# Cross-attention scores computed a second time with keys on the partitions, and the masked copies moved off ScalarE, in a decoder layer on one core

## The chip, the cores and the metric

One Trainium2 chip, one of its cores. The metric is the device time of one execution in microseconds (us), the median of several runs. Engines are named as in the profile: PE is TensorE (matmuls; PEld its weight loads), DVE is VectorE, ACT is ScalarE, POOL is GpSimd, SP is SyncE, which issues most DMAs. SBUF is the on-chip memory of 128 partitions, PSUM the eight banks of 128x512 float32 that matmuls write.

## The reference

A decoder layer on `x` and a context, both (32, 128, 128) in float32: 32 batches of 128 tokens, width 128. Three parts, each followed by adding to `x` and a layer norm without weights:

```
Q, K, V, G = heads(x@Wq), heads(x@Wk), heads(x@Wv), swish(x@Wg + bg)
ret = ((Q K^T / sqrt(8)) * decay[h, t, s]) V        # retention, 16 heads of 8
x = norm(x + (layernorm(ret) * gamma + beta) * G @ Wo + bo)

q, k, v = heads(x@q_w.T + q_b), heads(ctx@k_w.T + k_b), heads(ctx@v_w.T + v_b)
x = norm(x + softmax(q k^T / sqrt(8)) v @ o_w.T + o_b)   # cross-attention

rl = x@router_w.T + router_b + 0.1 * language_weights(x)
x = norm(x + sum over the top 2 of 8 experts of gate * (gelu(x w1 + b1) w2 + b2))
```

The change is in the scores of the two attentions, above all in the softmax of the second.

## The kernel before

The kernel is written with explicit queues: each engine has its own list of instructions, in the order in which the code emits them, and waits for counters (semaphores) that others raise. No scheduler moves anything.

**Stages.** First a loop of 38 steps over the 32 batches, in which a step `i` works on up to seven batches at once: batch `b0 = i` gets its projections, `b1 = i-1` its retention scores and gates, `b2` retention values, `b3` the cross projections and cross scores, `b4` the softmax, `b5` cross values, `b6` the router. Every fourth step also routes four batches (`n1`, `n2` in the code: language weights, top 2, positions by a matmul, `rank`). Then 71 tiles of 128 tokens sorted by expert go through the experts, and at the end both expert outputs are added and normed. Only the first stage is touched.

**Scores.** Heads have 8 channels, so four heads share 32 partitions. `scores` (L516) makes four matmuls, one for each quarter of 32 partitions: `kT` or `qxT` holds one operand for all 128 channels, `qg` or `kxg` the other in four copies (g = 0 to 3), each masked to one head per quarter. So one matmul writes a bank with four heads of 128x128. Retention: ScalarE copies `kT` and makes `qg` in four pieces (L779, L790), VectorE multiplies three banks with the decay into `p_ret` (L1034), ScalarE and POOL do the fourth (L855, L1416).

**Cross softmax.** The scores stand with queries on the partitions: VectorE takes the maxima of a bank's four heads (L1038, `mx`) and subtracts them (L1044, `s_sub`); TensorE transposes the four banks in 16 transposes (L530) into banks `T0` and `T1`, so that keys stand on the partitions; ScalarE takes exp into `p_exp` (L775); TensorE multiplies with the values (L537, together with a column of ones for the sum), `back` turns the result (L543), VectorE divides (L1118). The masked keys `kxg` come from ScalarE in four pieces with their bias (L783).

**What sets the order.** In a step TensorE's list is: values of b2 and b5, back, transposes of x1n and of the router rows (L578, L582), transposes of bank 0 of the softmax, back of b5, projections (L598 to L612), retention scores, transposes of the tails (L624, L627), softmax banks 1 and 2, output projections (L635, L637), softmax bank 3, cross scores, projections Wq and Wk (L654, L655). ScalarE's list begins with `kT`, half of `qg`, x1n, oT_ret, the other half of `qg`, row_buf. POOL's list starts only when the first eight batches of `x` have landed. PSUM is full: banks 0 to 3 hold scores, 4 and 5 are `T0` and `T1`, 6 and 7 hold the projections.

## Time and profile before

| | |
|---|---|
| median of 3 runs | 579.55 us (577.76 to 580.4) |
| profiled execution | 579.16 us |
| its span | 577.4 us, 18134 instructions |
| busy over the span | PE 89%, PEld 71%, DVE 76%, ACT 73%, POOL 55% |
| the loop over batches | up to about 400 us; experts to about 550 us |

The profile is of one execution. [...] A float32 matmul has two records, a float32 transpose one.

### The profile page before, as it was taken

How to read it: one execution, taken by the hardware profiler on the slowest of the kernel's cores; microseconds unless marked ns; L12 is line 12 of the kernel's file. 1: busy time of each engine (PE TensorE's matmuls, PEld its weight loads, DVE VectorE, ACT ScalarE, POOL GpSimd, SP SyncE). 2: the span in 40 equal slices, each digit the busy share in tenths (PEclk: the TensorE clock that was granted, in tenths of full speed). 3: DMA queues.
4: the chain of work that ended last, by engine and by line, in shares of the span. 5: the costliest groups of instructions: out<-in, count | busy, mean ns of one | idle time of the engine just before them, and what ended most of it. 6: DMA issues, size and time to landing. Idle time of an engine off the chain costs nothing. (4 is left out here: it accounts for less than half of the span.)

```text
span 577.4 us, 18134 instructions
## 1 busy us (share of the span) xinstructions
PE 514.4 (89%) x5391; PEld 409.1 (71%) x5392; DVE 438.9 (76%) x1470; ACT 421.1 (73%) x1288; POOL 317.9 (55%) x497
## 2 busy tenths in 40 slices
PE   3689999989989989989989987766789999999984
PEld 2446777767767767767767765545689999999931
DVE  2548898998998998998998999664546565665425
ACT  2358999889889889889889887654636565655516
POOL 0534444446656656656656655314777787777700
PEclk9959999999999999999999999885899999999998
DMA  7354000000010010010010000011222222222174
GB/s 235 116 193 165 12 20 10 16 16 20 28 33 19 28 32 19 27 32 22 23 37 20 27 23 17 20 31 46 85 70 73 62 70 71 62 69 66 44 255 182
DMA packets 30953, 34.58 MB, mean 60 GB/s; under 512 B 5608, under 2 KB 24300, under 8 KB 30496
## 3 DMA queue, kind: packets, MB, share of 16 engines
q1 hardware_dynamic: 26496, 25.07, 14.4%
q0 software_dynamic: 4384, 8.60, 4.4%
q8 instruction: 38, 0.62, 0.5%
q14 instruction: 35, 0.29, 0.2%
HBM read 22.49 MB, written 11.61 MB: 59 GB/s over the span
## 5 line engine op out<-in xcount | busy, mean ns | idle before, releaser
L896 ACT ACTIVATE hT<-bank,w_cur 128x128 f32<-128x128 f32 x284 | 80.8, 373 | 58.0 <-PE bank L667 57.9
L1437 POOL DMA_INDIRECT y_by_token<-y_sb,y_ids x71 | 76.4, 1077 | 20.3 <-issue 16.4
L1044 DVE TENSOR_TENSOR y_all<-bank,mx 128x512 f32<-128x512 f32 x128 | 86.9, 680 | 0.0
L1038 DVE TENSOR_REDUCE mx<-bank 128x4 f32<-128x512 f32 x128 | 82.4, 682 | 5.7 <-PE bank L520 5.6
L667 PE MATMUL bank<-xtT,w_cur 128*128 128x128 f32 x568 | 79.9, 287 | 4.1 <-DVE xtT L1249 3.9
L667 PEld LDWEIGHTS bank<-xtT,w_cur 128*128 128x128 f32 x568 | 73.1, 201 | 4.7 <-DVE xtT L1249 4.1
L775 ACT ACTIVATE y_all<-bank 128x512 f32<-128x512 f32 x128 | 74.7, 624 | 2.1 <-PE bank L530 2.1
L676 PE MATMUL bank<-w_sb,hT 128*128 x568 | 75.4, 277 | 0.3 <-ACT hT L896 0.3
L530 PE MATMUL bank<-ident_sb,y_all 128*128 128x128 f32 x512 | 73.6, 277 | 0.2
L1034 DVE TENSOR_TENSOR y_all<-bank,y_all 128x512 f32<-128x512 f32 x96 | 61.8, 683 | 15.6 <-PE bank L520 15.6
L1379 POOL DMA_INDIRECT rows_by_expert<-row_buf,dest x64 | 63.7, 995 | 17.2 <-issue 15.8
L676 PEld LDWEIGHTS bank<-w_sb,hT 128*128 128x128 f32 x568 | 69.5, 193 | 1.0 <-issue 0.9
L537 PE MATMUL bank<-y_all,values_pad 128*32 128x128 f32 x2048 | 64.7, 278 | 2.6 <-DVE count_bf L1265 2.5
L1416 POOL TENSOR_TENSOR y_all<-ret_raw,y_all 128x512 f32<-128x512 f32 x32 | 41.1, 1284 | 44.0 <-ACT ret_raw L855 44.0
L537 PEld LDWEIGHTS bank<-y_all,values_pad 128*32 128x32 f32 x2048 | 55.0, 111 | 9.1 <-issue 3.9
L530 PEld LDWEIGHTS bank<-ident_sb,y_all 128*128 128x128 f32 x512 | 57.8, 142 | 1.3 <-issue 0.5
L783 ACT ACTIVATE kxg<-bank,cols_sb 128x128 f32<-128x128 f32 x128 | 48.0, 461 | 0.0
L1399 POOL TENSOR_TENSOR ret_m<-ret_n,gate_mul 128x128 f32<-128x128 f32 x32 | 14.6, 457 | 59.1 <-DVE ret_n L1087 59.1
L779 ACT ACTIVATE qg<-bank,cols_sb 128x128 f32<-128x128 f32 x128 | 39.5, 365 | 0.0
L520 PE MATMUL bank<-qg,kT 32*128 32x512 f32 x256 | 39.2, 684 | 0.0
L520 PE MATMUL bank<-kxg,qxT 32*128 32x512 f32 x256 | 37.4, 655 | 1.1 <-DVE y_all L1034 0.5
L1309 DVE TENSOR_TENSOR y_raw<-bank,w_cur 128x128 f32<-128x128 f32 x71 | 20.7, 291 | 23.1 <-PE bank L676 16.2
(158 smaller groups left out, 1074.8 us busy)
## 6 DMA issues: line engine op xcount, KB each, us to landing
xt<-rows_by_expert SPq DMA_DIRECT2D x71, 65.0 KB, 1.8
y_all<-y_by_token SPq DMA_DIRECT2D x16, 256.0 KB, 5.7
w1b_sb<-in_w1b SPq DMA_DIRECT2D x1, 2576.0 KB, 9.0
xT<-in_x_T SPq DMA_DIRECT2D x32, 64.0 KB, 1.9
ctxT<-in_ctx_T SPq DMA_DIRECT2D x32, 64.0 KB, 2.6
w_sb<-in_w SPq DMA_DIRECT2D x1, 2048.0 KB, 7.9
out<-y_all SPq DMA_DIRECT2D x8, 256.0 KB, 2.2
x_all<-in_x SPq DMA_DIRECT2D x1, 1536.0 KB, 6.6
```

Source lines behind the costliest of these rows:

```text
L520: mm(SC[j][:], k[rows_j, :], q[rows_j, :, :].rearrange("p g s -> p (g s)"), start=True, stop=True).then_inc(done, 1)
L530: last = nc.tensor.transpose(ST[u][:, g * S:(g + 1) * S], s_sub[:, u, g * S:(g + 1) * S], ident_sb[:])
L537: last = mm(dst[32 * g:32 * g + 32, j * S:(j + 1) * S], v[:, G * j + g, :], p[:, j, g * S:(g + 1) * S], start=True, stop=True)
L667: last = mm(UP[r % USLOT][:, c * TILE:(c + 1) * TILE], w1_cur[r][:, c * 128:(c + 1) * 128], xtT[r % HSLOT][:], start=True, stop=True)
L676: last = mm(DOWN[r % 2][:, 0:D], hT[r % HSLOT][:, c, :], w2_sb[:, bass.ds(e, 1), c, :].rearrange("p e d -> p (e d)"), start=(c == 0), stop ...
L775: act.activation(p_exp[:, u, :], ST[u][:], ACT.Exp, scale=SCALE).then_inc(x_exp, 1)
L896: act.activation(hT[r % HSLOT][:, c, :], UP[r % USLOT][:, c * TILE:(c + 1) * TILE], ACT.Gelu, bias=w1_cur[r][:, F + c:F + c + 1]).then_inc ...
L1034: v.tensor_tensor(p_ret[:, j, :], SC[j][:], decay_sb[:, j, :], ALU.mult).then_inc(ret_masked, 1)
L1038: v.tensor_reduce(mx[:, G * j:G * j + G], SC[j][:].rearrange("p (g s) -> p g s", g=G), AX.X, ALU.max).then_inc(x_max, 1)
L1044: v.tensor_tensor(s_sub[:, j, :].rearrange("p (g s) -> p g s", g=G), SC[j][:].rearrange("p (g s) -> p g s", g=G), mx[:, G * j:G * j + G].u ...
L1379: g.indirect_dma_start(rows_by_expert[:, :], bass.IndirectOffsetOnAxis(ap=dest[n % 3][:, r, k:k + 1], axis=0), row_buf[n % 3][:, r, k, :], ...
L1437: g.indirect_dma_start(y_rows, bass.IndirectOffsetOnAxis(ap=y_ids[r][:, 0:1], axis=0), y_sb[r][:], None, bounds_check=NOWHERE - 1, oob_is_ ...
```

## The change

1. The cross scores are computed twice. The first time is as before, and VectorE takes the maxima from it (`mx`, now four columns of 32 for each quarter of the heads). The second time (`scores_by_key`) keys and queries change places, so that the scores come out with keys on the partitions, directly in `T0` and `T1`; the transposes, the subtraction on VectorE and `s_sub` go.
2. The maxima are subtracted by TensorE: VectorE splits each float32 maximum in three bfloat16 parts (`max_part`, two small subtractions), one bfloat16 matmul with an identity turns them, ScalarE copies them (`mxT`), and 16 bfloat16 matmuls with a matrix of -1 and 0 (`minus`) add their negative to the second scores.
3. The masked keys `kxg` are made by VectorE in one instruction, twice buffered, from the key projection, which now stands in `T1`. The masked queries `qg` are made by POOL in one instruction from a copy `qk_sb`, which ScalarE takes of queries and keys at once.
4. The order in all lists is changed with it: exp of banks 2 and 3 comes at the end of a step, and the small routing instructions of VectorE stand in other places.

The core of the diff (waits on the renamed counters, tile declarations and moved blocks without another content are left out):

```diff
+            def maxima_trans(b4, b3):
+                wait(pe, x_exp, 4 * upto(b4 - 1))
+                if on(b4):
+                    wait(pe, mx_parts, (PARTS - 1) * (b4 + 1))
+                if on(b3):
+                    wait(pe, ld_ctxT[b3 % 2], 16 * (b3 // 2 + 1))
+                    last = mm(T1[:, S:2 * S], W["k_w"], ctxT[b3 % 2][:], start=True, stop=True)
+                if on(b4):
+                    last = mm(T1[:, 0:S], mx_bf, ident_bf[:], start=True, stop=True)
+                last.then_inc(keys_maxima, 1)
+            def scores_by_key(b, pair, b5):
+                if pair == 0:
+                    wait(pe, mxT_ready, b + 1)
+                    wait(pe, kx_ready, upto(b + 1))
+                    wait(pe, x_tail_ready, upto(b5))
+                else:
+                    wait(pe, x_exp, 4 * b + 2)
+                for g in range(G):
+                    for j in (2 * pair, 2 * pair + 1):
+                        rows_j = slice(32 * j, 32 * j + 32)
+                        mm(ST[j][:, g * S:(g + 1) * S], kxg[b % 2][rows_j, g, :], qxT[b % 2][rows_j, :],
+                           start=(g == 0), stop=False)
+                for g in range(G):
+                    for j in (2 * pair, 2 * pair + 1):
+                        rows_j = slice(32 * j, 32 * j + 32)
+                        last = mm(ST[j][:, g * S:(g + 1) * S], minus[rows_j, g, :], mxT[rows_j, :],
+                                  start=False, stop=(g == G - 1))
+                        if g == G - 1:
+                            last.then_inc(x_keys, 1)
...
-            pe.wait_ge(pads_ready, 9)
+            pe.wait_ge(pads_ready, 12)
...
+                    wait(act, proj_qk, b1 + 1)
+                    wait(act, ret_scores, 4 * b1)
+                    act.activation(qk_sb[:].rearrange("p k s -> p (k s)"), MB[:, 0:2 * S], ACT.Copy).then_inc(qk_ready, 1)
...
+                if on(b4):
+                    wait(act, keys_maxima, b4 + 2)
+                    wait(act, x_keys, 4 * b4)
+                    act.activation(mxT[:], T1[:, 0:S], ACT.Copy).then_inc(mxT_ready, 1)
...
+                def max_part(k):
+                    if k == 0:
+                        wait(dve, x_max, 4 * (b4 + 1))
+                    else:
+                        wait(dve, mx_parts, (PARTS - 1) * b4 + k)
+                    v.tensor_tensor(mx[:, :, G * (k + 1):G * (k + 2)], mx[:, :, G * k:G * (k + 1)],
+                                    mx_top[:, :, G * k:G * (k + 1)], ALU.subtract).then_inc(mx_parts, 1)
...
+                if on(b3):
+                    wait(dve, keys_maxima, b3 + 1)
+                    wait(dve, mxT_ready, b4 + 1)
+                    wait(dve, x_keys, 4 * (b3 - 1))
+                    v.scalar_tensor_tensor(kxg[b3 % 2][:], T1[:, S:2 * S].unsqueeze(1).to_broadcast([D, G, S]),
+                                           cols_sb[:, COL_KB:COL_KB + 1], mask_cols.unsqueeze(2).to_broadcast([D, G, S]),
+                                           ALU.add, ALU.mult).then_inc(kx_ready, 1)
...
+                if on(b1):
+                    wait(pool, qk_ready, b1 + 1)
+                    wait(pool, ret_scores, 4 * b1)
+                    g.tensor_tensor(qg[:], qk_sb[:, 0:1, :].to_broadcast([D, G, S]),
+                                    mask_cols.unsqueeze(2).to_broadcast([D, G, S]), ALU.mult).then_inc(qg_ready, 1)
```

TensorE's list in a step of the full loop, from the retention scores (qg) to the projections of the next batch (xT), before (L530 are the transposes of the softmax, the second L520 the cross scores):

```order
L520 MATMUL bank<-qg,kT 128x512 x4
L624 MATMUL bank<-ident_sb,tail 128x128
L627 MATMUL bank<-ident_sb,tail 128x128
L530 MATMUL bank<-ident_sb,y_all 128x128 x8
L635 MATMUL bank<-w_sb,tailT 128x128
L637 MATMUL bank<-w_sb,tailT 128x128
L530 MATMUL bank<-ident_sb,y_all 128x128 x4
L520 MATMUL bank<-kxg,qxT 128x512 x4
L654 MATMUL bank<-xT,w_sb 128x128
```

and now (L563 are the second scores, L568 the maxima; L656 is the projection q_w, which stood ahead of the retention scores):

```order
L536 MATMUL bank<-qg,qk_sb 128x512 x4
L656 MATMUL bank<-x1T,w_sb 128x128
L663 MATMUL bank<-ident_sb,tail 128x128
L666 MATMUL bank<-ident_sb,tail 128x128
L563 MATMUL bank<-qxT,kxg 128x128 x8
L568 MATMUL bank<-mxT,minus 128x128 x8
L673 MATMUL bank<-w_sb,tailT 128x128
L675 MATMUL bank<-w_sb,tailT 128x128
L536 MATMUL bank<-kxg,qxT 128x512 x4
```

The first pair of quarters stands between the tails and the output projections, where eight transposes stood; the second pair (again x8 and x8) follows the cross scores directly, ahead of the next projections.

VectorE's list in the same step, before, from the maxima to the decays (L1044 are the subtractions):

```order
L1038 TENSOR_REDUCE mx<-bank 128x4 x2
L1062 SCALAR_TENSOR_TENSOR res_shift<-res_mv,res_rstd 128x2
L1044 TENSOR_TENSOR y_all<-bank,mx 128x512
...
L1071 BN_STATS ret_stats<-bank 128x6
L1076 BN_AGGR ret_mv<-ret_stats 128x2
...
L1083 RECIPROCAL den_r<-bank 128x16
L1087 TENSOR_SCALAR ret_n<-bank,ret_mv,ret_rstd 128x128
...
L1102 TENSOR_TENSOR values_pad<-bank,rows_sb 128x32x8
L1108 TENSOR_TENSOR gl<-bank,rows_sb 128x140
L1118 TENSOR_TENSOR tail<-bank,den_r 128x128
L1034 TENSOR_TENSOR y_all<-bank,y_all 128x512 x3
```

(the three other subtractions stand between the maxima, behind L1076 and behind L1087), and now:

```order
L1068 TENSOR_REDUCE mx<-bank 128x4 x2
L1092 SCALAR_TENSOR_TENSOR res_shift<-res_mv,res_rstd 128x2
...
L1076 TENSOR_TENSOR mx<-mx 128x4x4 x2
L1101 BN_STATS ret_stats<-bank 128x6
L1106 BN_AGGR ret_mv<-ret_stats 128x2
L1111 RECIPROCAL den_r<-bank 128x16
L1115 TENSOR_SCALAR ret_n<-bank,ret_mv,ret_rstd 128x128
L1121 TENSOR_TENSOR tail<-bank,den_r 128x128
L1127 SCALAR_TENSOR_TENSOR kxg<-bank,cols_sb 128x512
L1140 TENSOR_TENSOR values_pad<-bank,rows_sb 128x32x8
L1146 TENSOR_TENSOR gl<-bank,rows_sb 128x140
L1063 TENSOR_TENSOR y_all<-bank,y_all 128x512 x3
```

The four subtractions are replaced by two small ones behind the maxima and by the masked keys; the division of the tail stands ahead of the keys.

POOL's list at its start, before (L1390 adds `bo` to the first batches of `x`):

```order
L1390 TENSOR_TENSOR x_all<-x_all,rows_sb 128x128 x2
L1406 TENSOR_TENSOR gate_s<-gate_r,gl 128x128
L1409 TENSOR_TENSOR gate_mul<-gate_s,rows_sb 128x128
L1410 TENSOR_TENSOR gate_add<-gate_s,rows_sb 128x128
L1416 TENSOR_TENSOR y_all<-ret_raw,y_all 128x512
```

and now:

```order
L1426 TENSOR_TENSOR x_all<-x_all,rows_sb 128x128
L1423 TENSOR_TENSOR qg<-qk_sb,cols_sb 128x512
L1439 TENSOR_TENSOR y_all<-ret_raw,y_all 128x512
L1451 TENSOR_TENSOR gate_s<-gate_r,gl 128x128
L1454 TENSOR_TENSOR gate_mul<-gate_s,rows_sb 128x128
L1455 TENSOR_TENSOR gate_add<-gate_s,rows_sb 128x128
```

The masked queries of the first batch, which ScalarE made before, now stand behind POOL's first addition to `x`, and the fourth bank of the decay ahead of the gates.

## Rows read from the trace of the kernel before

**Rows 1.** The page's first part: busy us (share of the span) and instructions.
```profile
PE 514.4 (89%) x5391; PEld 409.1 (71%) x5392; DVE 438.9 (76%) x1470; ACT 421.1 (73%) x1288; POOL 317.9 (55%) x497
```

**Rows 2.** Busy us by stretch: PE, PEld, DVE, ACT, POOL, PE's clock, DMA.
```profile
60.00:340.00 280.00, 269.04 (x3359) 202.81 (x3358) 267.38 (x842) 255.16 (x768) 158.62 (x272) 1.00 0.08 23
```

**Rows 3.** Timeline of PE, a plain step: start, duration, engine, line, operation [idle before].
```profile
223.27 1.96 PE L537 MATMUL bank<-y_all,values_pad 128*32 128x128 f32 x64
...
225.66 0.33 PE L578 MATMUL bank<-ident_sb,x1n 128*128 128x128 f32 x1
226.15 0.33 PE L582 MATMUL bank<-ident_sb,row_buf 128*128 128x128 f32 x1 [0.16 <-ACT row_buf L808]
226.31 0.60 PE L530 MATMUL bank<-ident_sb,y_all 128*128 128x128 f32 x4
...
228.30 0.39 PE L612 MATMUL bank<-x1T,w_sb 128*128 128x128 f32 x2
228.62 1.14 PE L520 MATMUL bank<-qg,kT 32*128 32x512 f32 x8
...
229.85 0.27 PE L627 MATMUL bank<-ident_sb,tail 128*128 128x128 f32 x1
229.96 1.04 PE L530 MATMUL bank<-ident_sb,y_all 128*128 128x128 f32 x8
...
233.66 1.96 PE L537 MATMUL bank<-y_all,values_pad 128*32 128x128 f32 x64
```

**Rows 4.** Timeline of all engines, the same step: VectorE's decays.
```profile
229.84 1.89 DVE L1034 TENSOR_TENSOR y_all<-bank,y_all 128x512 f32<-128x512 f32 x3 [0.61 <-PE bank L520]
```

**Rows 5.** Timeline of all engines, a routing step.
```profile
200.72 1.95 PE L537 MATMUL bank<-y_all,values_pad 128*32 128x128 f32 x64
...
205.72 0.19 PE L550 MATMUL bank<-hot_sum,count_bf 128*128 128x40 bf16 x1
...
205.75 0.24 PE L552 MATMUL bank<-hot_sum,count_bf 128*128 128x32 bf16 x4
...
205.85 0.47 PE L604 MATMUL bank<-w_sb,ctxT 128*128 128x128 f32 x2
...
210.12 1.28 POOL L1416 TENSOR_TENSOR y_all<-ret_raw,y_all 128x512 f32<-128x512 f32 x1 [1.56 <-ACT ret_raw L855]
210.29 1.14 DVE L1014 TENSOR_TENSOR row_buf<-g_exp,row_buf 128x4 f32<-128x4 f32 x1
...
211.94 0.30 PEld L654 LDWEIGHTS bank<-xT,w_sb 128*128 128x128 f32 x2 [1.21 <-DVE res L1151]
...
212.59 1.96 PE L537 MATMUL bank<-y_all,values_pad 128*32 128x128 f32 x64
```

**Rows 6.** Groups by line: shapes, count, busy us, mean ns, idle before.
```profile
L1044 DVE TENSOR_TENSOR y_all<-bank,mx 128x512 f32<-128x512 f32 x128 | 86.9, 680 | 0.0
...
L783 ACT ACTIVATE kxg<-bank,cols_sb 128x128 f32<-128x128 f32 x128 | 48.0, 461 | 0.0
L1416 POOL TENSOR_TENSOR y_all<-ret_raw,y_all 128x512 f32<-128x512 f32 x32 | 41.1, 1284 | 44.0 <-ACT ret_raw L855 44.0
...
L779 ACT ACTIVATE qg<-bank,cols_sb 128x128 f32<-128x128 f32 x128 | 39.5, 365 | 0.0
L520 PE MATMUL bank<-qg,kT 32*128 32x512 f32 x256 | 39.2, 684 | 0.0
```

**Rows 7.** Timeline of DVE near the end of the loop.
```profile
383.01 0.17 DVE L1014 TENSOR_TENSOR row_buf<-g_exp,row_buf 128x4 f32<-128x4 f32 x1
```

**Rows 8.** Timeline of PE: a values stint of one batch alone.
```profile
364.54 1.08 PE L537 MATMUL bank<-y_all,values_pad 128*32 128x128 f32 x32
```

**Rows 9.** Timeline of all engines, the start of the program.
```profile
12.83 2.09 PE L520 MATMUL bank<-qg,kT 32*128 32x512 f32 x8
...
14.47 0.85 POOL L1390 TENSOR_TENSOR x_all<-x_all,rows_sb 128x128 f32<-128x128 f32 x2 [13.91 <-DMA x_all<-in_x]
...
18.61 1.94 PE L537 MATMUL bank<-y_all,values_pad 128*32 128x128 f32 x32 [2.53 <-DVE count_bf L1265]
```

More of the change, by code:

```diff
@@ L139, in decoder_layer @@
         x2T = sb("x2T", [D, S])
-        qxT = sb("qxT", [D, S])
-        kxg = sb("kxg", [D, G, S])
-        mx = sb("mx", [S, H])
+        qxT = [sb(f"qxT{k}", [D, S]) for k in range(2)]
+        kxg = [sb(f"kxg{k}", [D, G, S]) for k in range(2)]
+        mx = sb("mx", [S, J, 32])
+        mx_bf = mx[:].rearrange("p j c -> p (j c)").bitcast(BF16).rearrange("p (c h) -> p c h", h=2)[:, :, 1]
+        mx_top = mx_bf.rearrange("p (j c) -> p j c", j=J)
+        mxT = sb("mxT", [128, S], BF16)
+        ident_bf = sb("ident_bf", [128, 128], BF16)
+        minus = sb("minus", [128, G, S], BF16)
         oT_x = sb("oT_x", [128, J * S])
@@ L574, in step @@
                 if on(b3) or on(b6):
-                    wait(pe, qk_ready, 5 * upto(b1))
+                    wait(pe, qk_ready, upto(b1))
                     if on(b3):
@@ L644, in step @@
                     wait(pe, ret_raw_ready, upto(b1))
-                    wait(pe, qx_ready, 5 * (b3 + 1))
-                    scores(qxT, kxg, x_scores)
+                    wait(pe, qx_ready, b3 + 1)
+                    wait(pe, kx_ready, b3 + 1)
+                    scores(qxT[b3 % 2], kxg[b3 % 2], x_scores)
+                if on(b4):
+                    scores_by_key(b4, 1, b5)
                 if on(b0):
@@ L1114, in step @@
                     language_rec(n1)
-                if on(b5):
-                    wait(dve, den_ready, b5 + 1)
-                    wait(dve, tail_trans, tails(i - 1))
-                    v.tensor_tensor(tail[:, 1, :].rearrange("p (h d) -> p h d", d=DH), heads(T0[:], 0, DH),
-                                    den_r[:].unsqueeze(2).to_broadcast([S, H, DH]), ALU.mult).then_inc(x_tail_ready, 1)
-                if n2 is not None:
-                    hot_positions(n2)
                 if n1 is not None:
@@ L1141, in step @@
                     second_gates(n2)
-                if n1 is not None:
-                    top_values(n1)
                 for k, b, ready in halves:
@@ L1157, in step @@
                     v.bn_aggr(res_mv[:, k, :], res_stats[:, k, :]).then_inc(res_mv_ready, 1)
+                if n1 is not None:
+                    top_values(n1)
                 if n1 is not None:
```

193 lines of the change are left out of this document (87 added, 106 removed).

## The prediction

> **What bounds the kernel now.** The page's busy times come first [rows 1]: PE 89%, DVE 76%, ACT 73%, POOL 55%. A share over 577 us mixes stages, so next the busy times by stretch [rows 2]: from 60 to 340 us, where the loop over batches runs full, PE is busy 269.0 of 280 us, DVE 267.4, ACT 255.2, POOL 158.6, at the full granted clock (1.00). The expert stage after 400 us is not touched by the change. Two engines at 95% don't tell which one sets the step, so third the timeline of TensorE in one plain step [rows 3]. The values products (L537) start at 223.27 and again at 233.66: a plain step takes 10.39. Between them the starts follow one another nearly without a hole: four transposes take 0.60 and eight 1.04, so one costs (1.04 - 0.60) / 4 = 0.11, and most rows stand 0.11 a pass behind the last. The holes are few: L582 starts 0.49 behind L578, where 0.11 would do, since it waits for ScalarE's row_buf (0.38 lost). In the same step VectorE waits 0.61 us for the scores [rows 4]. So in a plain step TensorE is last, and VectorE has a little room. Every fourth step carries the routing of four batches; it takes 11.87 and the next 10.68 [rows 5], that is 11.87 + 10.68 - 2 x 10.39 = 1.77 more than two plain ones, and there TensorE waits 1.21 for VectorE's res. So VectorE binds one step in four, TensorE three.
>
> **The change, part by part.** All prices are per step.
>
> VectorE loses four subtractions (L1044, 0.68 each by [rows 6]; in a row such instructions follow one another every 0.60, as the three decays in 1.89 show [rows 4]), and gains the masked keys in one instruction on 512 columns out of PSUM, like L1044 (0.68), and two small ones on 16 columns, estimated at 0.17 each from the 4-column L1014 when nothing stands beside it [rows 7]. Net about 2.4 - 0.6 - 0.3 = 1.5 off. ScalarE loses four kxg (0.46 each), four qg (0.37 each, [rows 6]) and kT, nine pieces, and gains two copies, of 256 and of 128 columns: some 2.5 off. POOL gains one 128x512 product, 1.28 by L1416 [rows 6]; with it 158.6 us of 280 become 158.6 + 26 x 1.28 = 192, so it stays free. None of this shortens a plain step by itself, since TensorE is last there.
>
> TensorE loses 16 transposes: 16 x 0.11 = 1.76. It gains the second scores: 16 matmuls in float32 on 32 rows, each of two passes (the records of L520 are two per matmul, [rows 6]: 256 for 128 calls). How much can run side by side is shown by the values products: 64 passes last 1.96, 32 last 1.08 [rows 3, 8], so 32 more cost 0.88, which is eight times 0.11 for four quarters of the array at once; L520 shows the same for quarters by rows (eight passes of 512 columns in 1.14, not 8 x 0.44). The new code alternates two row quarters, so its 32 passes make 16 rounds of 0.11 = 1.76. **The transposes are replaced at their own price**, and what comes on top is the loss:
> - 16 bfloat16 matmuls for the maxima, 8 rounds of two. No row has a 128-column bfloat16 pass. From below the rank products, five of up to 40 columns: they start at 205.72 and L604 follows at 205.85 [rows 5], 0.03 each; from above a float32 pass, 0.11. I take 0.06, nearer the row of the same type: 0.48 (bounds 0.24 and 0.88).
> - The transpose of the maxima, one such pass: 0.06 (0.03 to 0.11). k_w only moves ahead; its price is unchanged.
> - A second stint in quarters. From L612 (228.30) to L627 (229.85) are 1.55 us [rows 3]; 2 x 0.11 for L612, 2 x 4 x 0.11 for the scores and 0.11 for L624 are 1.21, so going into quarters and out again costs 0.34. Pair 0 stands between full-array matmuls (tail transposes and Wo): 0.34 more. Pair 1 stands right behind the cross scores, also in quarters by rows; two values stints of one shape, which join at the price of their passes, say that this costs nothing (upper bound 0.34).
> - Given back: the wait of L582, since ScalarE has no qg groups ahead of row_buf any more: about 0.30 of the 0.38, and 0.05 of small waits. Bounds 0 and 0.45.
>
> Sum for a plain step: 0.48 + 0.06 + 0.34 - 0.35 = +0.53, thus 10.92 (bounds: 0.24 + 0.03 - 0.45 = -0.18, and 0.88 + 0.11 + 0.68 - 0 = +1.67).
>
> On the free joint of pair 1 a rule speaks: the Trainium skill, TensorEngine Tiling (Array Packing), Key Properties, says that a change of the tiling mode drains the array while a change of tile within a mode does not. The trace agrees with its first half (0.34); by its second half pair 1 is free as assumed, and without it every step would be 0.34 longer, some 9 us in all; no run here shows it yet.
>
> What hides the rest: the maxima and their parts are ready about 4 x 0.60 + 2 x 0.17 = 2.7 us after VectorE begins them, right behind the cross scores; TensorE gets to them only after pair 1 (1.1), the qk products (four passes, 0.44), the values (1.96) and six transposes (0.66 and the waits), some 4.2 us, so more than 1 us stays. The masked keys wait for the copy of the maxima; by the same count they end about 1 us ahead of pair 0, behind the scores (1.14) and the tails. The decays then start as the scores land. If that cover went, each 0.1 us late at pair 0 is 0.1 us a step.
>
> Routing steps: VectorE's work there falls by 1.5, so of the 1.77 I leave 0.40 (0.2 for the rank products on TensorE, 0.2 for VectorE being late with gl behind them): -1.37 in four. But in the step ahead of it four small instructions of the language weights (0.17 each at best, [rows 7], 0.7) stand ahead of the decays; now the wait of 0.61 covers them, then the decays start late and only what room there is before the cross scores covers them; I put +0.30 (bounds 0 and 0.7). Four steps: 4 x 0.53 - 1.37 + 0.30 = +1.05. The mean step is now (2 x 10.39 + 11.87 + 10.68) / 4 = 10.83, so the stretch from 60 to 340 holds 26, and one before and one after it look the same: 28 steps, 7 x 1.05 = **+7.4**.
>
> The start: the first masked queries move from ScalarE to POOL, whose queue stands until x_all has landed and adds bo first: 14.47 + 0.43 + 1.28 = 16.2, where the scores now start at 12.83 [rows 9]. Decays, the copies and the first values products (18.61, which wait for the last copy) follow them: **+3.4**, and two casts (ident_bf, minus) join that chain, 0.5 more; I count 3.4, as some of it may hide (bounds 0 and 4).
>
> The end: in the last cross step no retention work runs beside; there the four subtractions (2.4) leave a chain of waits, and the parts and the pairs join it (0.3 and, against the transposes, about 1): **-1** (bounds -2.5 and +1).
>
> Sum: 7.4 + 3.4 - 1 = +9.8 on the profiled execution's 579.16: 589. The median of the runs shown is 579.55, 0.4 above it, which changes nothing at this size.
>
> **Rivals.**
> (a) Faster: TensorE's rounds are cheaper than I price them (0.24 for the maxima, no charge for the second stint), so that a plain step becomes 10.39 + 0.24 + 0.03 - 0.35 = 10.31, and the routing steps win 1.37. Four steps: -0.32 - 1.37 + 0.30 = -1.4, times 7 is -9.8, with start and end 579.16 - 9.8 + 2.4 = 572. For it: VectorE and ScalarE do become free. Against: the 0.34 is read straight off the rows, and without it taken away a plain step stays above 10.39. Chance 0.14.
> (b) That the gain of the routing steps just pays for the rest (a plain step of +0.2): four steps 0.80 - 1.37 + 0.30 = -0.27, in all -1.9, with start and end 579.16 - 1.9 + 2.4 = 579.7. Chance 0.11.
> (c) Slower still, by a new wait: the parts of the maxima read two operands in SBUF. L1014 is such an instruction: 0.17 alone, 1.14 beside POOL's L1416, ending with it [rows 5, 7]. If the parts meet POOL's new 1.28 us product or its gates, up to 1.28 is added where 1 us is free, and the copy, the keys and pair 0 come late: 0.3 to 0.5 a step, 28 x 0.4 = 11 more, 600. Against: by my count they end before the queries are copied. Chance 0.16.
> The Trainium skill, SBUF — State Buffer, Who interferes with whom, says that a VectorE instruction with two SBUF inputs and a GpSimd instruction that reads SBUF exclude each other for the whole instruction. The trace agrees (1.14 against 0.17); by this rule (c) is the case as soon as the two meet.
> (d) Two row quarters don't run side by side: 16 rounds more, +1.76 a step, 28 x 1.76 = 49, 638. L520's four quarters speak against it. Chance 0.03.
>
> **How the numbers follow.** Forecast 0.56 (own range 583 to 597: the unknown 0.24 to 0.88 of the maxima is -0.24 to +0.40 a step, -7 to +11, which I narrow to two thirds). What this kernel can tell from no change is about 0.5%, 3 us. Slower: 0.56 + 0.16 + 0.03 = 0.75; same 0.11; faster 0.14. The range for eight in ten goes from 577, which leaves out most of (a), to 603, which takes in (c).
>
> **What would show it.** A plain step of 10.8 to 11.1 with TensorE's pairs at 1.1 to 1.2 each; VectorE and ScalarE waiting on TensorE in every step; first values products near 22; routing steps within 0.5 of plain ones. A plain step under 10.4 makes the forecast wrong, and so does a pair of over 1.5 or a wait of the maxima's transpose for VectorE.

## The result and the profile after

The changed kernel takes 590.79 us (median of four runs, 589.34 to 593.46) against 579.43 of the kernel before (four runs, 577.76 to 580.40): ratio 1.0204, 95% interval 1.0161 to 1.0248. It is slower by about 2%, as forecast (589). Whether the sum came about as it was worked out is another question, and the profile answers it term by term. The profiled execution is the longest of the four, 593.46 us with a span of 591.6, so the spans differ by 14.2 us where the medians differ by 11.4.

The page's first part (busy us, share of the span, instructions), to be held against [rows 1]:

```profile
PE 539.0 (91%) x6447; PEld 438.6 (74%) x6448; DVE 408.9 (69%) x1441; ACT 357.1 (60%) x1064; POOL 348.6 (59%) x529
```

and the busy time from 60 to 340 us (PE, PEld, DVE, ACT, POOL, then PE's clock, DMA share, GB/s), to be held against [rows 2]:

```profile
60.00:340.00 280.00, 277.39 (x4116) 217.22 (x4114) 234.99 (x783) 196.34 (x565) 178.43 (x288) 1.00 0.09 24
```

VectorE fell from 267.4 to 235.0 of 280 us, ScalarE from 255.2 to 196.3, POOL rose from 158.6 to 178.4; TensorE rose from 269.0 to 277.4. Before, three engines were almost full; now one is, TensorE, with 277.4 of 280 us.

The 35 values products (L537 before, L576 after) cut both traces into stretches that can be subtracted:

| stretch, us | before | after | difference | forecast |
|---|---|---|---|---|
| up to the 1st values products | 18.61 | 20.34 | +1.73 | +3.4 |
| 1st to 4th | 32.96 | 29.06 | -3.90 | 0 |
| 4th to 31st, 27 steps | 291.10 | 300.83 | +9.73 | +7.4 (28 steps) |
| 31st to 35th | 44.64 | 48.97 | +4.33 | -1 |
| from there to the end (expert stage) | 190.1 | 192.4 | +2.3 | 0 |

**A plain step** of TensorE after the change, its timeline (start, duration, operation, count of passes), answers [rows 3]:

```profile
216.20 2.00 PE L576 MATMUL bank<-y_all,values_pad 128*32 128x128 f32 x64
...
218.62 0.27 PE L617 MATMUL bank<-ident_sb,x1n 128*128 128x128 f32 x1
218.76 0.33 PE L621 MATMUL bank<-ident_sb,row_buf 128*128 128x128 f32 x1
218.92 0.40 PE L546 MATMUL bank<-ctxT,w_sb 128*128 128x128 f32 x2
...
220.63 1.14 PE L536 MATMUL bank<-qg,qk_sb 32*128 32x512 f32 x8
221.70 0.49 PE L656 MATMUL bank<-x1T,w_sb 128*128 128x128 f32 x2
...
222.13 0.27 PE L666 MATMUL bank<-ident_sb,tail 128*128 128x128 f32 x1
222.34 1.16 PE L563 MATMUL bank<-qxT,kxg 32*128 32x128 f32 x16
223.33 0.39 PE L568 MATMUL bank<-mxT,minus 32*128 32x128 bf16 x8
223.65 0.49 PE L673 MATMUL bank<-w_sb,tailT 128*128 128x128 f32 x2
...
224.29 1.14 PE L536 MATMUL bank<-kxg,qxT 32*128 32x512 f32 x8
225.27 1.06 PE L563 MATMUL bank<-qxT,kxg 32*128 32x128 f32 x16
226.16 0.39 PE L568 MATMUL bank<-mxT,minus 32*128 32x128 bf16 x8
226.48 0.49 PE L692 MATMUL bank<-xT,w_sb 128*128 128x128 f32 x2
...
227.12 1.63 PE L576 MATMUL bank<-y_all,values_pad 128*32 128x128 f32 x52
```

From 216.20 to 227.12 are 10.92 us, the forecast's number, and no row of TensorE in it shows a wait. Records of neighbours overlap, so work is priced by the distance between starts. Pair 0 (L563 and L568) lies between L666 and L673: 223.65 - 222.13 - 0.11 for L666 itself = 1.41. Pair 1 follows the cross scores: 226.48 - 224.29 = 2.19; scores alone take 221.70 - 220.63 = 1.07 in the same step, so it costs 1.12. Together 2.53 in place of 1.76 for 16 transposes.

**The long step**, one in four (204.27 to 216.20, 11.93), beside the plain one that follows it; timeline of VectorE, POOL and TensorE:

```profile
206.51 1.20 DVE L1076 TENSOR_TENSOR mx<-mx 128x16 f32<-128x16 f32 x2
206.65 1.04 POOL L1423 TENSOR_TENSOR qg<-qk_sb,cols_sb 128x512 f32<-128x512 f32 x1 [0.22 <-ACT qk_sb L830]
207.10 0.33 PE L621 MATMUL bank<-ident_sb,row_buf 128*128 128x128 f32 x1
207.81 0.46 PE L546 MATMUL bank<-ctxT,w_sb 128*128 128x128 f32 x2 [0.38 <-issue]
...
218.01 0.38 DVE L1076 TENSOR_TENSOR mx<-mx 128x16 f32<-128x16 f32 x2
218.31 1.03 POOL L1423 TENSOR_TENSOR qg<-qk_sb,cols_sb 128x512 f32<-128x512 f32 x1
```

The two small instructions that make the parts of the maxima last 0.38 us in the plain step and 1.20 in the long one, where they begin just as POOL's masked queries do and end with them (207.71 and 207.69). L546, which waits for the parts, starts 0.71 behind L621 there and 0.16 in the plain step: 0.55 of the 1.0 by which the step is long. With their usual 0.38 the parts would have ended at 206.89, ahead of L621, so the meeting is enough to make this wait. It is the forecast's rival (c), but in one step of four.

### The profile page after: what moved, and what is told of

Same layout as the page of the kernel before. It is cut to its first block and busy times, and to the rows that moved or that the text cites. A ratio compares the mean times of both kernels' runs of the same rounds, so it can differ in the third digit from the quotient of the medians.

```text
span 591.6 us, 20124 instructions
## 1 busy us (share of the span) xinstructions
PE 539.0 (91%) x6447; PEld 438.6 (74%) x6448; DVE 408.9 (69%) x1441; ACT 357.1 (60%) x1064; POOL 348.6 (59%) x529
## 5 line engine op out<-in xcount | busy, mean ns | idle before, releaser
L814 ACT ACTIVATE y_all<-bank 128x512 f32<-128x512 f32 x128 | 69.4, 594 | 28.5 <-PE bank L568 28.4
L563 PEld LDWEIGHTS bank<-qxT,kxg 32*128 32x128 f32 x1024 | 67.0, 192 | 21.6 <-ACT y_all L814 11.8
L714 PE MATMUL bank<-w_sb,hT 128*128 x568 | 77.4, 282 | 0.5 <-ACT hT L925 0.5
L1414 POOL DMA_INDIRECT rows_by_expert<-row_buf,dest x64 | 63.8, 996 | 23.6 <-issue 14.2
L563 PE MATMUL bank<-qxT,kxg 32*128 32x128 f32 x1024 | 73.7, 283 | 0.5 <-ACT y_all L814 0.5
L714 PEld LDWEIGHTS bank<-w_sb,hT 128*128 128x128 f32 x568 | 71.4, 198 | 1.0 <-issue 0.9
L576 PE MATMUL bank<-y_all,values_pad 128*32 128x128 f32 x2048 | 66.2, 281 | 4.5 <-ACT y_all L814 2.5
L576 PEld LDWEIGHTS bank<-y_all,values_pad 128*32 128x32 f32 x2048 | 55.2, 112 | 10.4 <-ACT y_all L814 3.2
L864 ACT ACTIVATE qxT<-bank,cols_sb 128x128 f32<-128x128 f32 x32 | 11.8, 368 | 63.1 <-PE bank L656 63.1
L1423 POOL TENSOR_TENSOR qg<-qk_sb,cols_sb 128x512 f32<-128x512 f32 x32 | 33.2, 1039 | 19.4 <-ACT qk_sb L830 17.7
L536 PE MATMUL bank<-qg,qk_sb 32*128 32x512 f32 x256 | 38.1, 665 | 3.1 <-POOL qg L1423 3.1
L536 PE MATMUL bank<-kxg,qxT 32*128 32x512 f32 x256 | 37.4, 655 | 0.6 <-DVE y_all L1063 0.6
L1489 POOL TENSOR_TENSOR y_sb<-y_raw,xt 128x128 f32<-128x128 f32 x68 | 27.7, 407 | 12.7 <-DVE y_raw L1344 11.3
L1277 DVE CAST y_ids<-xt 128x1 int32<-128x1 f32 x71 | 10.8, 152 | 35.2 <-issue 30.3
```

The lines of the kernel that those rows point to most:

```text
L536: mm(SC[j][:], k[rows_j, :], q[rows_j, :, :].rearrange("p g s -> p (g s)"), start=True, stop=True).then_inc(done, 1)
L563: mm(ST[j][:, g * S:(g + 1) * S], kxg[b % 2][rows_j, g, :], qxT[b % 2][rows_j, :], start=(g == 0), stop=False)
L576: last = mm(dst[32 * g:32 * g + 32, j * S:(j + 1) * S], v[:, G * j + g, :], p[:, j, g * S:(g + 1) * S], start=True, stop=True)
L714: last = mm(DOWN[r % 2][:, 0:D], hT[r % HSLOT][:, c, :], w2_sb[:, bass.ds(e, 1), c, :].rearrange("p e d -> p (e d)"), start=(c == 0), stop ...
L814: act.activation(p_exp[:, u, :], ST[u][:], ACT.Exp, scale=SCALE).then_inc(x_exp, 1)
L1414: g.indirect_dma_start(rows_by_expert[:, :], bass.IndirectOffsetOnAxis(ap=dest[n % 3][:, r, k:k + 1], axis=0), row_buf[n % 3][:, r, k, :], ...
```

## The experiments

All twelve, with the whole time against the kernel before, and the stretches as above from one profile each (in us). Each ratio is to executions of the kernel before that were timed along with that run; their medians are 578.27 to 579.96. The loop (4th to 31st) repeats: the changed kernel was profiled twice, 300.83 and 300.87.

| run | whole, ratio to before [95%] | 1st values at | loop | 31st to 35th |
|---|---|---|---|---|
| before | 579.43 | 18.61 | 291.10 | 44.64 |
| changed | 590.79, 1.0204 [1.0161, 1.0248] | 20.34 | 300.83 | 48.97 |
| e1, no subtraction | 586.93, 1.0139 [1.0088, 1.0190] | 20.13 | 293.48 | 47.44 |
| e2, one part | 586.95, 1.0162 [1.0086, 1.0238] | 20.45 | 297.78 | 44.26 |
| e3, queries on POOL alone | 581.65, 1.0061 [1.0024, 1.0097] | 19.30 | 291.35 | 45.45 |
| e4, pair 0 early | 596.77, 1.0323 [1.0247, 1.0399] | 20.32 | 302.30 | 47.52 |
| e5, before reordered | 582.73, 1.0066 [1.0028, 1.0104] | 17.08 | 293.70 | 45.76 |
| e6, e3 reordered | 581.94, 1.0057 [1.0024, 1.0091] | 19.79 | 291.00 | 44.38 |
| e7, keys on VectorE alone | 578.89, 1.0025 [0.9991, 1.0058] | 17.49 | 292.63 | 43.37 |
| e8, changed, trimmed | 587.09, 1.0179 [1.0122, 1.0236] | 17.68 | 297.95 | 47.58 |
| e9, before, hole filled | 579.46, 0.9995 [0.9964, 1.0025] | 17.57 | 291.49 | 44.77 |
| e10, half of e9 | 579.64, 1.0007 [0.9976, 1.0038] | 17.46 | 291.24 | 45.18 |
| e11, changed again | 592.96, 1.0215 [1.0146, 1.0283] | 20.17 | 300.87 | 50.60 |
| e12, e6 trimmed | 581.49, 1.0036 [0.9999, 1.0072] | 17.52 | 293.79 | 46.32 |

### What the new work costs

**e1**, the changed kernel without the bfloat16 products:

```
-                        last = mm(ST[j][:, g * S:(g + 1) * S], minus[rows_j, g, :], mxT[rows_j, :],
-                                  start=False, stop=(g == G - 1))
```

> The changed kernel without the 16 bfloat16 matmuls per batch that subtract the maxima (the scores go to the exponential unsubtracted; everything else, the maxima's transpose and copy included, stays). Theory A, TensorE's own passes set the plain step: these are 8 rounds of 0.06 us, so the plain step falls from 10.92 to about 10.44, and the whole by about 28 x 0.48 = 13 us, to 577 to 579. Rival B, a chain over VectorE or ScalarE (copy of the maxima, keys, exponentials) holds the step and TensorE only looks full: the step stays within 0.1 us of 10.92 and the whole within 3 us of 590.8.

The values products of the step behind a long one, then pair 0 in a plain step, on TensorE:

```profile
214.47 1.08 PE L571 MATMUL bank<-y_all,values_pad 128*32 128x128 f32 x32 [0.30 <-ACT y_all L809]
...
219.69 1.16 PE L563 MATMUL bank<-qxT,kxg 32*128 32x128 f32 x16
220.78 0.49 PE L668 MATMUL bank<-w_sb,tailT 128*128 128x128 f32 x2
```

A pair now takes 1.09 from L563 to the next product where it took 223.65 - 222.34 = 1.31: 0.22 for four rounds, 0.055 a round, and plain steps are 10.48 and 10.58. So in the plain step A holds and B falls. But four steps became only 0.90 shorter (43.78 against 44.68 from the 23rd to the 27th values products), not 1.9: the long step stays at 11.82, since it is VectorE and ScalarE that are late there, and the step behind it at 10.91, since the values then wait for the exponentials of pair 1, which the rounds had covered. The loop fell by 7.35, the whole by some 4, not by 13: in the other steps the engines that B names do hold part of the time.

**e2**, one part of the maxima:

```
-PARTS = 3
+PARTS = 1
...
-                    wait(pe, mx_parts, (PARTS - 1) * (b4 + 1))
+                    wait(pe, x_max, 4 * (b4 + 1))
...
-                    max_part(0)
-                    max_part(1)
```

> The changed kernel with only one bfloat16 part of the maxima: the two small VectorE instructions that make the other parts are gone; TensorE does the same matmuls. (The subtracted number is then the maximum cut to bfloat16, the same for all keys of a row.) Theory A, the long step in four (11.92) is long because these two meet POOL's masked queries (1.20 us instead of 0.38) and the maxima's transpose waits for them: the long step falls to 11.1, plain steps stay 10.92, the whole falls by about 7 x 0.8 = 5.6 us, to 585. Rival B, the long step is held by the rest of VectorE's routing work: it stays above 11.7, and the whole falls by at most 1 us.

The long step on TensorE:

```profile
206.90 0.33 PE L621 MATMUL bank<-ident_sb,row_buf 128*128 128x128 f32 x1
207.06 0.40 PE L546 MATMUL bank<-ctxT,w_sb 128*128 128x128 f32 x2
```

L546 is back at 0.16 behind L621; the long step is 11.38, plain steps 10.92. The cause is A's; its size is 0.55, not 0.8, and the loop is 3.05 shorter. The remaining 0.46 reads in the rows as VectorE late with res_shift, and the rank products on TensorE; no run takes these away.

**e4**, pair 0 in one stint with the retention scores:

```
                     scores(qk_sb[:, 1, :], qg, ret_scores)
+                if on(b4):
+                    scores_by_key(b4, 0, b5)
...
                     last.then_inc(tail_trans, 1)
-                if on(b4):
-                    scores_by_key(b4, 0, b5)
+                if on(b3):
+                    wait(pe, ret_n_ready, upto(b2))
+                    mm(MA[:, 0:S], W["q_w"], x1T[:], start=True, stop=True).then_inc(proj_x, 1)
```

> The changed kernel with pair 0 of the second scores directly behind the retention scores, so that both are one stint in quarters of the array, then the tail transposes, q_w and the output products; ScalarE's copies in the same order. Theory A, the second stint costs 0.29 us a step (1.41 for pair 0 against 1.12 for pair 1 in the trace): TensorE's own work falls to 10.63 a step, but the copy of the tails, about 0.6 us, loses pair 0 as its cover and only q_w (0.33) stands beside it, so the plain step comes to 10.8 to 10.9 and the whole to 586 to 590. Rival B, the joint costs nothing and 1.41 is something else: 10.92 plus the uncovered copy, 11.2, the whole 597 to 600.

A plain step on TensorE (L661 and L664 are the tails, L668 is q_w, L672 the product that needs ScalarE's copy of the tails):

```profile
234.67 1.14 PE L536 MATMUL bank<-qg,qk_sb 32*128 32x512 f32 x8
235.63 1.06 PE L563 MATMUL bank<-qxT,kxg 32*128 32x128 f32 x16
...
236.84 0.33 PE L661 MATMUL bank<-ident_sb,tail 128*128 128x128 f32 x1
...
237.12 0.39 PE L668 MATMUL bank<-x1T,w_sb 128*128 128x128 f32 x2
237.75 0.49 PE L672 MATMUL bank<-w_sb,tailT 128*128 128x128 f32 x2 [0.25 <-ACT tailT L866]
```

Scores and pair 0 take 236.84 - 234.67 = 2.17; with 1.07 for the scores pair 0 costs 1.10, where it cost 1.41. A second stint in quarters is worth 0.31 us (the forecast had 0.34), and a pair that follows in the same mode costs its passes. The Trainium skill says so in TensorEngine Tiling (Array Packing), Key Properties: a change of the tiling mode drains the array, a change of tile does not. This trace agrees. The step is no shorter for it (10.99): L672 now stands 0.63 behind q_w, about 0.4 more than two passes, because the copy of the tails lost its cover. B's 11.2 fell, but so did A's 10.8 to 10.9; of the whole, 597, the loop explains 1.5 us over the changed kernel. The profiled execution took 594.66, only 1.2 more than that of the changed kernel (593.46); what made two others of the four take 599 and 601 is not known, as they were not profiled.

### The parts alone, and what held the kernel before

**e3**, the kernel before with the masked queries on POOL:

```
-                        act.activation(qg[:, g, :], MB[:, 0:S], ACT.Copy, scale=mask_cols[:, g:g + 1]).then_inc(qk_ready, 1)
+                    g.tensor_tensor(qg[:], qk_sb[:, 0:1, :].to_broadcast([D, G, S]),
+                                    mask_cols.unsqueeze(2).to_broadcast([D, G, S]), ALU.mult).then_inc(qg_ready, 1)
```

> The kernel before with one part of the change alone: the masked queries made by POOL from one ScalarE copy of queries and keys, POOL's order as in the changed kernel; the four masked keys stay on ScalarE, the subtraction on VectorE, the transposes on TensorE. Theory A, ScalarE's queue is what held TensorE at the transpose of row_buf: that wait (0.38) goes, the plain step falls from 10.39 to about 10.05, and with the first values products 1.7 us later the whole comes to 570 to 573. Rival B, VectorE (267 of 280 us busy) takes over at once: plain steps of 10.3 to 10.4, the whole 577 to 580. Rival C, the queries of POOL come too late for the scores in every step: plain steps over 10.5, the whole over 582.

A plain step (L579 is x1n, L583 row_buf, L612 k_w; VectorE's L1082 is ret_n, for which k_w waits):

```profile
232.04 0.27 PE L579 MATMUL bank<-ident_sb,x1n 128*128 128x128 f32 x1
232.29 0.33 PE L583 MATMUL bank<-ident_sb,row_buf 128*128 128x128 f32 x1
...
233.95 0.34 DVE L1082 TENSOR_SCALAR ret_n<-bank,ret_mv,ret_rstd 128x128 f32<-128x128 f32 x1
...
234.34 0.49 PE L612 MATMUL bank<-ctxT,w_sb 128*128 128x128 f32 x2
```

row_buf stands 0.25 behind x1n instead of 0.49 [rows 3], so that wait did shrink; but k_w starts right when ret_n ends (234.29), and the plain step is 10.37. The gain ran into VectorE, as B said. Its plain step came (10.3 to 10.4); the whole, 581.65, lies above its 577 to 580.

**e5, e10, e9, e6**: four attempts to fill the hole of the kernel before by order alone. e5 and e10, on ScalarE and on TensorE:

```
-                if on(b1):
-                    query_groups(range(2, G))
                 if on(b6):
                     rows_b6, r = row_slot(b6)
...
+                if on(b1):
+                    query_groups(range(2, G))
...
+                    if on(b4):
+                        score_trans(b4, 0)
                     if on(b6):
                         wait(pe, row_ready, b6 + 1)
```

and on VectorE (e5, e6, e9; e6 is e3 with it, e9 is e10 with it):

```
-                    softmax_sub(1)
                 if on(b2):
                     wait(dve, ret_back, b2 + 1)
                     v.bn_stats(ret_stats[:], heads(MA[:], 0, DH)).then_inc(ret_stats_ready, 1)
+                if on(b4):
+                    softmax_sub(1)
```

> The kernel before, nothing added: ScalarE makes row_buf ahead of query groups 2 and 3, VectorE takes the retention statistics ahead of the second subtraction. With the queries on POOL the wait of TensorE for row_buf (0.38) did shrink, but the step stayed at 10.37, since k_w then waited for ret_n. Theory A, TensorE's holes in the plain step of the kernel before are these two, one behind the other, and both are a matter of order: the plain step falls from 10.39 to 10.05 to 10.2, the whole by 5 to 9 us, to 570 to 574. Rival B, VectorE as such is full (267 of 280 us): the plain step stays at 10.3 to 10.4 and the whole within 2 us of the kernel before.

> The kernel before with the masked queries on POOL, and VectorE's retention statistics ahead of the second subtraction. Theory A, the wait for ret_n was what the queries on POOL ran into: the plain step falls from 10.37 to about 10.1, with the first values products 0.7 us later than in the kernel before the whole comes to 571 to 576. Rival B, POOL's queue (queries ahead of ret_m and the tail) holds the tails' transposes: the plain step stays over 10.3 and the whole at 580 to 583.

> The kernel before, order only: TensorE transposes the first quarter of the subtracted scores ahead of row_buf, into the hole in which it waits for row_buf, and VectorE takes the retention statistics ahead of the second subtraction, so that k_w does not wait for ret_n in turn. Theory A, these two waits are what stands between the plain step of the kernel before (10.39) and TensorE's own work: 10.05 to 10.15, the loop 6 to 9 us shorter, the whole 570 to 574. Rival B, another chain (VectorE's maxima and subtractions, or ScalarE's queue) holds the step as soon as TensorE is earlier: 10.3 or more, the whole within 3 us of the kernel before.

> As the run before, but with the transposes' move alone, VectorE's order unchanged. Theory A: the hole at row_buf (0.38) is filled, and k_w then waits for ret_n (it stood 0.15 behind its forerunner and can gain hardly anything): plain step 10.3 to 10.39. Rival B, ret_n does not hold it: the same 10.05 to 10.15 as with both moves.

Plain steps came out at 10.50 (e5), 10.40 (e10 and e9) and 10.37 to 10.40 (e6); no theory held by which the loss of one or two waits would bring a step near 10.1. In e5 the transpose of x1n waits for the queries:

```profile
224.08 0.33 PE L578 MATMUL bank<-ident_sb,x1n 128*128 128x128 f32 x1 [0.33 <-ACT qg L779]
```

in e9 the hole is one operation further on, between row_buf and the transposes of oT_x, which come next in ScalarE's queue:

```profile
233.10 0.27 PE L584 MATMUL bank<-ident_sb,row_buf 128*128 128x128 f32 x1
233.48 0.66 PE L543 MATMUL bank<-ident_sb,oT_x 128*128 128x128 f32 x4
```

and in e6 the tail's transpose stands 1.23 behind the scores instead of 1.07, 0.16 late behind POOL's queue; that is e6's rival B, and e12 below tests it. The rows of the kernel before fit a ring: in the plain step TensorE loses 0.38 to ScalarE's row_buf [rows 3], VectorE waits 0.61 for TensorE [rows 4], and so does ScalarE:

```profile
223.38 0.28 ACT L790 ACTIVATE kT<-bank 128x128 f32<-128x128 f32 x1 [0.47 <-PE bank L655]
```

Whether a shorter step is to be had by relieving all three at once without new work was not run.

**e7**, the masked keys by VectorE in one instruction, alone:

```
-                    key_groups(range(G))
...
+                    v.scalar_tensor_tensor(kxg[:], MA[:, S:2 * S].unsqueeze(1).to_broadcast([D, G, S]),
+                                           cols_sb[:, COL_KB:COL_KB + 1], mask_cols.unsqueeze(2).to_broadcast([D, G, S]),
+                                           ALU.add, ALU.mult).then_inc(kx_ready, 1)
```

> The kernel before with another part of the change alone: the masked keys by VectorE in one instruction (behind the copy of the queries, ahead of the decays), the queries stay on ScalarE, subtraction and transposes as before. Theory A, VectorE has 0.61 us of room in a plain step and none in a routing step: 0.74 more makes the plain step 10.5 to 10.7 and the routing step 12.4 to 12.7, the whole 584 to 590. Rival B, the copies taken from ScalarE (1.5 us a step) give more than VectorE loses: 576 or less.

```profile
60.00:340.00 280.00, 265.46 (x3330) 200.63 (x3325) 276.85 (x860) 223.55 (x658) 158.54 (x272) 1.00 0.08 23
```

VectorE is at 276.9 of 280 us, and the loop is 1.5 us longer: a plain step 10.34, the one ahead of a long step 10.88, the long one 11.83. Neither theory held; the whole is the same. Taken alone, the queries on POOL cost the loop 0.3 and the keys 1.5. By subtraction most of the +9.73 belongs to the second scores with their maxima, which no run has by themselves; e1, without the subtraction, takes 7.35 of it away.

**e12**, e6 with the first batch's queries on ScalarE (as in e8 below) and POOL's add behind the tail:

```
-                if on(b0):
-                    g.tensor_tensor(x_all[:, b0, :], x_all[:, b0, :], R["bo"], ALU.add).then_inc(xbo_ready, 1)
...
                     g.tensor_tensor(tail[:, 0, :], ret_m[:], gate_add[b2 % 2][:], ALU.add).then_inc(ret_tail_ready, 1)
+                if on(b0):
+                    g.tensor_tensor(x_all[:, b0, :], x_all[:, b0, :], R["bo"], ALU.add).then_inc(xbo_ready, 1)
```

> The kernel before with the masked queries on POOL and the retention statistics early (as two runs ago), and now the first batch's queries on ScalarE again and POOL's add on x_all behind the tail of the retention. In that run's plain step the tail's transpose stood 0.16 us late behind POOL, whose add (0.46) stood ahead of ret_m. Theory A, POOL's queue is what is late last there: plain step 10.37 to 10.2, the loop 4 us shorter, first values products 2 us earlier, the whole 574 to 578, so 1 to 4 us better than the kernel before. Rival B, TensorE, ScalarE and VectorE wait for one another in a ring that POOL is not part of: plain step 10.3 to 10.4, the whole 578 to 581.

The profiled execution, 586.02, is the second longest of twelve, but its loop ran at the full granted clock (1.00 from 60 to 340 us). Plain steps are 10.31, as B has it, not A's 10.2, but the long step went from 11.97 to 12.75. Its rows:

```profile
204.51 1.12 DVE L973 TENSOR_TENSOR hot<-steps_sb,top_f 128x64 f32<-128x64 f32 x1
204.51 1.04 POOL L1388 TENSOR_TENSOR qg<-qk_sb,cols_sb 128x512 f32<-128x512 f32 x1
```

The same instruction takes 0.21 in the kernel before. Here it met POOL's queries, like the parts of the maxima, and TensorE then waits 1.04 for what follows from it (hot_sum). In e12's first routing step they did not meet: the instruction took 0.21 and the step 11.95. No version that was run is faster than the kernel before beyond its interval.

### Start and end

**e8**, e2 with the first batch's queries on ScalarE, and pair 1 ahead of the cross scores in the last four steps:

```
+                if on(b4) and not on(b0):
+                    scores_by_key(b4, 1, b5)
                 if on(b3):
                     wait(pe, ret_masked, 3 * upto(b1))
...
+                    if b1 == 0:
+                        for g in range(G):
+                            q = act.activation(qg[:, g, :], MB[:, 0:S], ACT.Copy, scale=mask_cols[:, g:g + 1])
+                        q.then_inc(qg_ready, 1)
```

> The changed kernel with one bfloat16 part, the first batch's queries on ScalarE again, and in the last four steps (no query and key products left) pair 1 ahead of the cross scores. Theory A: first values products 1 to 1.5 us earlier (19 to 19.5), the last four steps 1 to 1.5 us shorter together at equal clock, the loop as with one part (plain 10.92, long step 11.4): the whole 583 to 586. Rival B, what start and end cost is the clock granted there and not the order: the whole stays at 586 to 588.

First values products at 17.68 against 20.45 in e2: POOL's queue at the start costs 2.8, more than A's 1 to 1.5. The last four steps became 3.3 longer, not shorter: pair 1 ahead of the cross scores waits 0.2 to 0.8 for the exponentials of pair 0, and the clock differs, so the order's share is not known. The whole is the same.

**e11**, the changed kernel again, nothing edited:

> The changed kernel once more, nothing edited, for a second profile of it. Theory A, the last four steps cost 49.0 us in its first profile because the clock fell to its lower level there, and the order of work is not slower than before (44.6): another profile shows 44 to 49 there and the loop from the fourth to the thirty-first values products within 0.3 us of 300.83. Rival B, the last four steps cost 49 in every execution, as pair 1's exponentials stand alone there: 48.5 to 49.5 again.

50.60 in the last four steps is outside both ranges. Two stretches of TensorE near the end, of the changed kernel and of e2 (columns as above; the clock is the third number from the right; 1.00 is the level of 2.4 GHz and 0.50 that of 1.2):

```profile
372.00:382.00 10.00, 6.89 (x82) 5.04 (x84) 7.02 (x33) 5.17 (x15) 4.67 (x6) 0.92 0.09 28
382.00:392.00 10.00, 8.15 (x82) 6.30 (x78) 5.27 (x27) 2.88 (x8) 0.29 (x1) 0.50 0.20 47
```

```profile
372.00:382.00 10.00, 7.73 (x122) 6.04 (x126) 6.98 (x34) 6.01 (x17) 4.67 (x6) 1.00 0.09 28
382.00:392.00 10.00, 6.80 (x90) 5.61 (x82) 3.25 (x20) 4.57 (x14) 2.25 (x3) 0.76 0.30 67
```

and the step that ends in the 34th values products (L617 is x1n, L536 the cross scores), first in the changed kernel, then in e2:

```profile
374.79 0.30 PE L617 MATMUL bank<-ident_sb,x1n 128*128 128x128 f32 x1 [0.94 <-ACT x1n L822]
...
380.43 2.09 PE L536 MATMUL bank<-kxg,qxT 32*128 32x512 f32 x8
...
385.82 1.94 PE L576 MATMUL bank<-y_all,values_pad 128*32 128x128 f32 x32 [1.17 <-ACT y_all L814]
```

```profile
378.14 1.14 PE L536 MATMUL bank<-kxg,qxT 32*128 32x512 f32 x8
...
381.57 1.08 PE L576 MATMUL bank<-y_all,values_pad 128*32 128x128 f32 x32 [1.17 <-ACT y_all L814]
```

The step takes 13.06 in the changed kernel (from 372.76), 13.05 in its second profile, and 9.50 in e2 (from 372.06), whose code differs there by the two small instructions alone. The clock makes 1.96 of these 3.56 us: from the cross scores to the values products are 385.82 - 380.43 = 5.39, almost all at 0.50, and 381.57 - 378.14 = 3.43 at 1.00. The other 1.6 lie ahead of the cross scores, at the upper level in both: there the changed kernel waits for x1n and for the parts of the maxima, while e2 had lost time to the lower level one step earlier (0.59 from 366 to 370 us; that step took 14.03 against 12.40). Before the clock fell in the changed kernel, TensorE was busy for 6.9 of 10 us, with waits of about 1 us. In both the products wait 1.17 for ScalarE's last exponentials (L814).

## Where the prediction was right, and where it missed

**The plain step: right in its terms.** 10.92 forecast, 10.92 measured. The 16 float32 rounds cost what 16 transposes cost; the bfloat16 rounds 0.44 (taken 0.48); the transpose of the maxima 0.09, from L548 to the next row (taken 0.06); the second stint 0.29 to 0.31 (taken 0.34); pair 1 is free of a joint (1.12 = 8 x 0.11 + 4 x 0.06); row_buf stands 0.14 behind x1n where it stood 0.49, so its wait is gone (0.35). The measured terms add up to +0.48 where the step shows +0.53; that the forecast agrees to 0.01 is luck. Its first reading was less exact: it called TensorE the last engine in a plain step of the kernel before, and e3, e5, e6, e9 and e10 fit a ring there. The give-back came all the same; that this is because the change relieved ScalarE and VectorE at once is argued from e3, where only ScalarE was relieved and the step kept 10.37.

**The routing steps: mis-sized.** +1.05 in four steps was forecast; from the 23rd to the 27th values products it is 44.68 - 43.36 = +1.32. The term that missed is the -1.37: the long step kept 1.0 of the 1.77 excess, not 0.4. Of that, 0.55 is rival (c). The forecast had counted that the parts end before the queries are copied; in the plain step they just touch (parts until 218.39, queries from 218.31), and in the long step, where VectorE has routing work ahead of them, they fall into the queries. The Trainium skill, SBUF — State Buffer, Who interferes with whom, has it that a VectorE instruction with two inputs in SBUF and a GpSimd instruction that reads SBUF exclude each other for the whole instruction. The traces agree: 1.20 against 0.38 here, and 1.12 against 0.21 in e12. The +0.30 for the step ahead did not come: it is 10.92 like the others. The forecast also misread [rows 5]: the 1.21 are idle time of the weight loads, and the matmul itself waited less in that long step of the kernel before:

```profile
211.97 0.46 PE L654 MATMUL bank<-xT,w_sb 128*128 128x128 f32 x2 [0.40 <-DVE res L1151]
```

That wait is gone after the change, but it was a smaller part of the excess than the forecast took it for.

**The start: mechanism right, size off.** The rows:

```profile
13.48 0.45 POOL L1426 TENSOR_TENSOR x_all<-x_all,rows_sb 128x128 f32<-128x128 f32 x1 [12.91 <-DMA x_all<-in_x]
13.89 1.04 POOL L1423 TENSOR_TENSOR qg<-qk_sb,cols_sb 128x512 f32<-128x512 f32 x1
...
20.34 1.08 PE L576 MATMUL bank<-y_all,values_pad 128*32 128x128 f32 x32 [2.03 <-DVE minus L1300]
```

The queries do stand behind x_all, but x_all landed at 13.48, not at 14.47 as in [rows 9], so they were made 1.3 earlier than forecast; values at 20.34 where 22 was said. Against the one profile of before the price is 1.73; but the six other profiles in which ScalarE makes the first queries have 17.08 to 17.68, and against them it is 2.7 to 3.3. In these two profiles the next steps more than give it back: from the 1st to the 4th values products the changed kernel took 29.06 and the kernel before 32.96. The windows of 28 to 42 us, before and then after:

```profile
28.00:42.00 14.00, 12.11 (x79) 7.21 (x82) 5.47 (x15) 7.28 (x25) 4.34 (x8) 0.51 0.52 194
```

```profile
28.00:42.00 14.00, 10.73 (x112) 7.21 (x112) 9.24 (x23) 6.77 (x21) 8.36 (x15) 0.88 0.65 228
```

TensorE's clock was at its lower level there before (0.51) and mostly at the upper after (0.88). Over all profiles this stretch is 28.1 to 34.1, without an order by kernel, so the -3.90 is chance and not credited to the change.

**The end: missed.** -1 was forecast, +4.33 and in the second profile +5.96 measured. Two things were left out: pair 1 now stands last, so that the values products wait 1.17 for its exponentials, where the transposes of the kernel before stood ahead of the cross scores and no such wait shows; and the clock, which is worth 2.0 us in one step. e2, at the upper level in that step, needs 44.26 for the four steps, no more than the kernel before. How much of the rest is order and how much clock is open, and so is whether the change makes the lower level likelier there. Four of the five profiles of changed kernels with pair 1 last show 47.4 to 50.6 and e2 44.3, the eight of the kernel before and its variants 43.4 to 46.3; the mean granted clock of the stretch is 0.75 to 0.90 in the five and 0.85 to 0.93 in the eight.

**The sum.** Loop +9.73 where +7.4 stood, end +4.33 where -1 stood, start and the steps behind it -2.2 where +3.4 stood, and 2.3 in the expert stage that the change does not touch (189.9 to 193.8 over all profiles). So 589 against 590.8 is partly errors that cancel; the loop, which decides the sign, was right in direction and short by a quarter. Rivals (a), (b) and (d) are out: the plain step is not 10.31, not +0.2, and two row quarters do run side by side; (c) came in one step of four. Of its signs, the plain step and pair 1 came. Pair 0 took 1.41 where 1.1 to 1.2 was said, although the forecast's own terms for it, 0.88 + 0.24 + 0.34, give 1.46; the long steps lie 1.0 above plain ones, not within 0.5; and in them the transpose of the maxima does wait for VectorE, which it had named as a sign of being wrong.

## What to carry to other kernels

Where several engines are each over 90% busy in a loop, count them as a ring: taking work from one of them, or filling one hole by order, bought nothing here (e3, e6, e9), while new work on the one that then comes last is paid for (some 0.83 us on TensorE, less a wait of 0.35, in a step that grew by 0.53). Price a replaced operation by passes, then add what stands around the passes: the joint of a second stint in quarters and the rounds that correct the result made up nearly the whole loss of the plain step. And when small VectorE instructions with two SBUF inputs and a long POOL instruction stand next to each other in one kind of step, look at the other kinds of step before calling them apart.

## What the runs showed of the hardware that was not expected

- A VectorE instruction on 16 or 64 columns lasts until the POOL instruction that it meets has ended: 1.20 for two that take 0.38, 1.12 for one that takes 0.21. Each order of work had such a meeting in its long step: L1014 in the kernel before (1.14 against 0.17, [rows 5, 7]), the parts in the changed kernel, and another small one once they were gone (hot, 0.51 in e2 against 0.33 in the changed kernel and 0.21 before).
- The same step of one kernel repeated to 0.01 us in two profiles (13.06 and 13.05), with the lower level in both, and the end of such a step takes 5.39 there and 3.43 at the upper level; over the start, the end and the expert stage the profiles of all kernels spread by 4 to 7 us, while the 27 steps of the loop repeat to 0.04 (300.83 and 300.87). A loss of 1% in the loop is therefore read from the trace, not from one run's time.
